# Attention scores from one float32 product instead of three float32r products of split halves

## What was changed

k is stored once in float32, q of the tile is copied once into a buffer by ScalarE, and each column group of the scores is one float32 matmul. The low parts, VectorE's and GpSimd's operations that made them and the two semaphores between high and low part go.

```diff
@@ -1506,8 +1506,8 @@
         cols = sb("cols", [128, 3, KC])
         rows = {n: sb(n + "_rows", [P, D]) for n in ("bv", "bo", "m_b2")}
 
-        KT, V = sb("KT", [128, 2, HEADS, NODES], F32R), keep.self_in
-        q_parts = sb("q_parts", [128, 2, 2, HEADS, P], F32R)
+        KT, V = sb("KT", [128, HEADS, NODES]), keep.self_in
+        q_cur = sb("q_cur", [128, 2, HEADS, P])
         QT = keep.agg[:, 0:HEADS * NODES].rearrange("p (h n) -> p h n", h=HEADS)
         cond = sb("cond_cur", [COND_ROWS, 2, P], F32R)
         z, zT = sb("z", [P, 2, D]), sb("zT", [128, KC, W2P])
@@ -1543,11 +1543,10 @@
             sem(n) for n in ("qc", "S", "max", "neg", "P", "PT", "O", "inv", "att"))
         s_old = sem("old_x")
         s_blank, s_ch, s_cw = sem("blank"), sem("cond_w_high"), sem("cond_w")
-        s_qh, s_Kh = sem("q_high"), sem("K_high")
         s_e = [sem(f"turn{b}") for b in range(3)]
         s_aT, s_aTe, s_wo, s_x = (sem(n) for n in ("aT", "aTe", "wo", "x"))
         started = [*(s for s in st.values()), s_K, s_Ke, s_Q, s_Qe, s_V, s_Ve, s_h, s_he, s_m2, s_x2, s_qc, s_S, s_max, s_neg,
-                   s_P, s_PT, s_O, s_inv, s_att, *s_e, s_aT, s_aTe, s_wo, s_x, s_qh, s_Kh, s_ch, s_cw]
+                   s_P, s_PT, s_O, s_inv, s_att, *s_e, s_aT, s_aTe, s_wo, s_x, s_ch, s_cw]
         block = ctx.enter_context(nc.Block())
 
         def blocks(eng, body):
@@ -1626,12 +1625,6 @@
 
             def body(blk):
                 stage("a", rows["bo"], w_in["wo"], 32, blk, NT * blk)
-                with pool.Fori(0, PAIRS) as i:
-                    for u in range(2):
-                        c = NT * blk + 2 * i + u
-                        pool.wait_ge(s_qh, H + c + 1)
-                        pool.tensor_tensor(q_parts[:, u, 1, :, :], QT[:, :, at(2 * i + u, P)], q_parts[:, u, 0, :, :].bitcast(F32),
-                                           ALU.subtract).then_inc(s_qc, 1)
                 stage("m", rows["m_b2"], w_in["mlp"], 48, blk, NT * blk)
 
             pool.memset(cond_raw[:, :, :], 0.0).then_inc(s_blank, 1)
@@ -1675,9 +1668,9 @@
                         act.wait_ge(s_K, H + c0 + 2 * i + half + 1)
                         for h in range(2):
                             head = 2 * half + h
-                            ins = act.activation(KT[:, 0, head, at(i, W2P)], pair_half[:, half, h * W2P:(h + 1) * W2P], ACT.Identity,
+                            ins = act.activation(KT[:, head, at(i, W2P)], pair_half[:, half, h * W2P:(h + 1) * W2P], ACT.Identity,
                                                  bias=cols[:, 1, head:head + 1])
-                        ins.then_inc(s_Kh, 1)
+                        ins.then_inc(s_Ke, 1)
 
                 with act.Fori(0, PAIRS - 1) as i:
                     back(i, lambda: conds(i + 1))
@@ -1687,7 +1680,7 @@
 
                 def queries(i, u):
                     act.wait_ge(s_S, H + HEADS * (c0 + 2 * i + u - 1))
-                    act.activation(q_parts[:, u, 0, :, :], QT[:, :, at(2 * i + u, P)], ACT.Copy).then_inc(s_qh, 1)
+                    act.activation(q_cur[:, u, :, :], QT[:, :, at(2 * i + u, P)], ACT.Copy).then_inc(s_qc, 1)
 
                 def exponent(i, u, h):
                     q = HEADS * (c0 + 2 * i + u) + h
@@ -1814,10 +1807,8 @@
                     q = HEADS * c + h
                     pe.wait_ge(s_qc, H + c + 1)
                     pe.wait_ge(s_max, H + q)
-                    for mine, other in ((0, 0), (0, 1), (1, 0)):
-                        for at0, n in SCORE:
-                            mm = pe.matmul(score[:, at0:at0 + n], q_parts[:, u, mine, h, :], KT[:, other, h, at0:at0 + n],
-                                           start=(mine + other == 0), stop=(mine == 1))
+                    for at0, n in SCORE:
+                        mm = pe.matmul(score[:, at0:at0 + n], q_cur[:, u, h, :], KT[:, h, at0:at0 + n], start=True, stop=True)
                     mm.then_inc(s_S, 1)
 
                 def slots(i, first, last):
@@ -1949,14 +1940,6 @@
                 dve.sem_inc(gate, 1)
 
                 def back(i, more):
-                    for half in range(2):
-                        dve.wait_ge(s_Kh, H + c0 + 2 * i + half + 1)
-                        for h in range(2):
-                            head = 2 * half + h
-                            ins = dve.scalar_tensor_tensor(KT[:, 1, head, at(i, W2P)], pair_half[:, half, h * W2P:(h + 1) * W2P],
-                                                           cols[:, 1, head:head + 1], KT[:, 0, head, at(i, W2P)].bitcast(F32),
-                                                           ALU.add, ALU.subtract)
-                        ins.then_inc(s_Ke, 1)
                     if more:
                         front_a(i + 1)
                     for half in range(2):
```

## What the kernel has to compute

```python
q = (x @ wq + bq).reshape(N, H, Dh) * Dh ** (-0.5)      # N = 1250, H = 4, Dh = 128
k = (x @ wk + bk).reshape(N, H, Dh)
v = (x @ wv + bv).reshape(N, H, Dh)
scores = jnp.einsum('ehd,ehd->eh', q[src], k[dst])
smax = jax.ops.segment_max(scores, src, num_segments=N)
ex = jnp.exp(scores - smax[src])
denom = jax.ops.segment_sum(ex, src, num_segments=N)
attn = ex / denom[src]
out = jax.ops.segment_sum(attn[:, :, None] * v[dst], src, num_segments=N)
return out.reshape(N, D) @ wo + bo
...
for i in range(NUM_BLOCKS):                             # 4 blocks
    y = _cond_layer_norm(x, cond, ...)
    y = _sparse_attention(y, src, dst, wq[i], ...)
    x = x + y
    y = _cond_layer_norm(x, cond, ...)
    y = relu(y @ m_w1[i] + m_b1[i]) @ m_w2[i] + m_b2[i]
    x = x + y
```

## Where the time went without the edit

| what | before |
|---|---|
| median of three runs | 4364.73 us |
| span of the profiled execution | 4374.8 us |
| PE busy | 3442.3 us (79%) |
| DVE busy | 2166.8 us (50%) |
| ACT busy | 1438.1 us (33%) |
| POOL busy | 1261.6 us (29%) |
| score matmuls (L1819), records | 1440, busy 320.8 us |
| products with v (L1850), records | 3200, busy 376.2 us |
| low part of q on POOL (L1633) | 40 operations, busy 46.5 us |

### Its profile

One profiled execution on the slowest core, in us unless ns is written; L12 is line 12 of the kernel. 1 busy time (PEld: TensorE's weight loads), 2 busy tenths in 40 slices (PEclk: granted clock), 3 DMA queues, 4 the chain that ended last, 5 costly groups with the idle time before them and its releaser, 6 DMA issues. The chain is left out here.

```text
span 4374.8 us, 53242 instructions
## 1 busy us (share of the span) xinstructions
PE 3442.3 (79%) x16000; PEld 2323.7 (53%) x16001; DVE 2166.8 (50%) x3988; ACT 1438.1 (33%) x1822; POOL 1261.6 (29%) x1100
## 2 busy tenths in 40 slices
PE   5598898889767775566048998999989998899754
PEld 2243444444355552244036885688667876688522
DVE  1165666556566663446634653456435553465422
ACT  0167576767623332222211321133112321132111
POOL 0276666666244442233310002100110011000222
PEclk9888889888888887678569998999999999999867
DMA  2345545554333320243320011000100010000125
GB/s 76 86 132 151 148 144 152 150 151 142 106 118 119 117 108 26 57 129 100 114 85 18 29 37 44 0 35 23 45 24 29 24 51 24 18 29 20 35 80 162
DMA packets 208682, 343.56 MB, mean 79 GB/s; under 512 B 72781, under 2 KB 86383, under 8 KB 208580
## 3 DMA queue, kind: packets, MB, share of 16 engines
q1 hardware_dynamic: 105972, 223.35, 15.0%
q0 software_dynamic: 90880, 106.08, 9.1%
q10 hardware_dynamic: 11728, 12.84, 1.0%
HBM read 251.94 MB, written 89.83 MB: 78 GB/s over the span
## 5 line engine op out<-in xcount | busy, mean ns | idle before, releaser
L466 PE MATMUL p_B<-w,pre 128*125 128x512 f32 x1280 | 588.3, 619 | 6.8 <-DVE pre L485 6.8
L1695 ACT ACTIVATE b_area<-b_area,b_neg 125x1250 f32<-125x1250 f32 x160 | 214.1, 1338 | 662.2 <-DVE b_neg L1989 662.2
L466 PEld LDWEIGHTS p_B<-w,pre 128*125 128x125 f32 x1280 | 248.1, 197 | 327.2 <-issue 321.5
L1850 PE MATMUL b_bank<-self_in,b_probT 125*125 125x128 f32 x3200 | 376.2, 273 | 2.4 <-DVE b_area L2022 2.4
L1850 PEld LDWEIGHTS b_bank<-self_in,b_probT 125*125 125x125 f32 x3200 | 364.9, 188 | 20.5 <-issue 20.5
L1986 DVE CUSTOM_DVE_ANT_0 b_area<-b_bank,b_area 125x1250 f32<-125x1250 f32 x160 | 233.5, 1459 | 242.5 <-PE b_bank L1819 214.1
L1819 PE MATMUL b_bank<-b_KT,b_q_parts 128*125 128x512 f32 (+1 forms) x1440 | 320.8, 368 | 32.5 <-DVE b_top L1986 28.1
L1633 POOL TENSOR_TENSOR b_q_parts<-agg,b_q_parts 128x500 fp32r<-128x500 f32 x40 | 46.5, 1161 | 903.2 <-ACT b_q_parts L1690 903.2
L550 POOL TENSOR_TENSOR msg_parts<-msg_cur,msg_parts 125x512 fp32r<-125x512 f32 x147 | 197.5, 1348 | 301.9 <-ACT msg_parts L644 301.9
L1774 PE MATMUL b_bank<-b_zT,b_area 128*128 128x250 f32 x1280 | 278.5, 378 | 4.9 <-ACT b_zT L1654 4.9
L1620 POOL TENSOR_TENSOR b_rstd<-b_var,minus_half 125x1 f32<-125x1 f32 x80 | 54.9, 686 | 777.2 <-DVE b_var L90 777.2
(11 more groups left out here) (306 smaller groups left out, 6106.8 us busy)
## 6 DMA issues: line engine op xcount, KB each, us to landing
msg_cur<-messages SPq DMA_DIRECT2D x196, 250.0 KB
messages<-pre SPq DMA_DIRECT2D x40, 1000.0 KB
b_area<-log_counts SPq DMA_DIRECT2D x40, 610.4 KB
f_w<-in_L_ffn_w ACTq DMA_DIRECT2D x24, 512.0 KB
f_rows<-expert_rows SPq DMA_DIRECT2D x27, 392.0 KB
expert_results<-f_result SPq DMA_DIRECT2D x27, 392.0 KB
attr<-in_attr_T SPq DMA_DIRECT2D x80, 125.0 KB, 9.4
expert_rows<-no_rows SPq DMA_DIRECT2D x40, 206.0 KB
```

What stands on the lines that cost most here:

```text
L466: mm = pe.matmul(pB[:, j, :], pre1[:, 1 - u, k, j * P:(j + 1) * P], w2[:, k, :], start=(k == 0), stop=(k == KC - 1))
L1695: act.activation(prob[:, h % 2, :], prob[:, h % 2, :], ACT.Exp, bias=neg[:, h % 2, :], accum_out=den[:, h % 2, :]).then_inc(s_P, 1)
L1850: mm = pe.matmul(att_sum[:, h * DH:(h + 1) * DH], probT[:, h % 2, t, :], V[:, t * D + h * DH:t * D + (h + 1) * DH], start=(t == 0), stop=( ...
```

## A guess before measuring

The prediction took TensorE to bound the attention stage, so a slot costs TensorE's own time. From 4364.7 us it added 59 us for 160 slots and took off 2 us for block starts: 4422 us, range 4402 to 4438.

## On the chip

Slower: a run takes 1.3% more time than it did.

The changed kernel took 4431.35 us (median of four runs, 4426.88 to 4433.5). Its ratio to the kernel before is 1.0132, with a 95% interval from 1.0116 to 1.0148, so 51 to 65 us slower. The plain difference of medians depends on which runs of the kernel before stand beside it: with the first four (median 4366.24 us) it is 65 us, with the 13 later ones that the experiments use (4373.41 us) it is 58 us.

A forecast was written before the change was run, and what follows sets the result against it.

The forecast's parts named there:

- The step to the slot's price: Attention stage: scores go from 1.73 us to 2.10 us, so each slot grows by 0.37 us, 160 slots by 59 us.
- the price before: Attention slot before: nine float32r score matmuls take 1.73 us, from their first weight load to that of the transposes.
- 2 us were granted for it: Starts of blocks: 2 us taken off the kernel time; relief of the other engines was said to hardly pay.
- about 1 us sooner: Projections: VectorE can begin the next pair's normalisation about 1 us sooner, but TensorE reaches that only after the products for v.
- The counter-case: Scores: six records at 0.19 us each, 1.15 us; slot loses 0.58 us, kernel 4272 us; faster by over 0.3%: 0.04.
- The total, 4422 us: Whole kernel: 4364.7 + 59 - 2 = 4422 us, range 4402 to 4438; chance of slower by over 0.3%: 0.92.

## Afterwards

### Why the prediction was right

The main cause is TensorE's time for float32 columns. In the attention stage TensorE is busy without a gap (60.00 of 60.00 us, before and after, at the full granted clock), so every microsecond of a slot's matmuls is paid 160 times. A set of scores (1250 columns) costs three float32r products of 0.575 us, 1.73 us in all, before and one float32 product of 2.10 us after, and the slot (one head of one tile of rows) went from 5.01 to 5.38 us. With the products alone changed, and all splits still made, the kernel took 4431.15 us, the same as the whole change (4431.35 us).

**The step to the slot's price held, in part by luck.** The forecast took the 0.43 us of a 512-column float32 record from another float32 product of the same stage, scaled it to 226 columns, counted two records to a product and came to 2.10 us, 0.37 us a slot and 59 us in all. Measured: 0.43 us a record, 0.19 us for the short one, 0.37 us a slot (5.38 less 5.01), and 59.5 us more between the first and last score matmul. That the short record could be scaled by its columns was shown by cutting the same 1250 columns into ten records: 2.11 us, and a kernel of 4433.16 us.

The luck is in the price before, 1.73 us. The forecast read it from one weight load to another and set it against a sum of matmul steps. Taken alike, the two sets differ by less: 0.29 us by their loads (1.73 and 2.02) and 0.30 us from the first score matmul to the first transpose (1.80 and 2.10). The slot nevertheless grew by 0.37 us, because the first matmul of a float32r set starts 0.08 us sooner after the products with v than a float32 one does (2.11 us after their start, and 2.19) and its own first step is longer by as much (0.31 us, later ones 0.23 to 0.24). What three float32r products really cost a slot was shown by leaving two of them out: the slot fell from 5.01 to 3.85 us, 0.58 us a product, so 1.73 us was the right figure, though the forecast had not shown that.

The Trainium skill says in "FP8 and Floating Point Precision" (TensorE Precision Notes) that a true float32 product takes four passes through the array. By that page an estimate for 1250 columns, at one column a clock and 2.4 GHz, is 4 x 1250 / 2.4 = 2083 ns; the trace agrees with 2.10 us in the sum, but it lists a product as two records and shows no single pass.

**The removal of the low parts gave nothing that could be measured, where 2 us were granted for it.** With the splits gone and the scores made as three float32r products of unsplit operands, the kernel took 4371.18 us beside 4373.41 us of before (ratio 0.9985 to 1.0009), and between first and last score matmul 1655.0 us beside 1654.8. The reason was rightly seen: TensorE's 64 matmuls for k and q run on as one stretch (14.77 us before, 14.52 after), so it does not wait for VectorE's low part of k. One size was off. VectorE was to start the next pair's normalisation about 1 us sooner; in the first pair of a stage it starts 14.45 us sooner (7.50 us after the stage's opening operation, before 21.95). The forecast counted VectorE's own work on the low part and not its wait for ScalarE's halves of k, behind which the normalisation stood. It made no difference, because the transposes that use the result stand behind the products for v in TensorE's order and came 33.25 us after that operation, before 33.50.

**The counter-case did not come about.** It had the six records run at the 0.19 us pace of the nine and the kernel end at 4272 us. A 512-column float32 record of the scores steps by 0.43 us, as one of the product with wo does. Nor was 0.19 us a pace of the nine: it was their mean, with steps of 0.23 to 0.24 us for 512 columns and 0.10 us for 226.

**The total, 4422 us, lies 9 us under the median.** Nearly all of this is in the number that the forecast started from, not in the price of the change. It started from 4364.73 us, the median of three runs of the kernel before; 13 later runs of the same kernel have a median of 4373.41 us, and its single runs lie anywhere from 4363.01 to 4384.67 us. Against the 13 the change costs 58 us, where 57 were forecast, and in the trace 59.5 us against 59. How the runs of one kernel come to differ was not looked into; in the profiled executions the part outside the first and last score matmul varies between 2704 and 2723 us, while the part inside repeats to 0.2 us for equal products.

### What to carry to other kernels

Where TensorE is the bound, count what it streams, not the number of matmuls: one float32 product of 1250 columns (2.10 us) cost more than three float32r products together (1.73 us), since a float32r product cost only 0.575 us. Work taken from engines that TensorE does not wait for, here 80 us on VectorE and GpSimd by the page, was worth nothing measurable. The price of a replaced matmul is best read from a record of the same kind in the same stage, by the step from one weight load to the next, not by the recorded duration, which overlaps its neighbour. Read both forms by the same measure, and check the sum against the whole slot: a set of records can shift a little of its time onto its neighbours. And start from many runs of the kernel before: the median of three lay 8.7 us under that of 13 here, nearly the whole error of the forecast.

### What the runs showed of the hardware that was not expected

Idle time that the load queue shows as "issue" need not be a cost. Six float32 records had 0.24 us of it ahead of most loads, ten shorter ones had none, and both took 2.1 us.

A weight load of 0.19 us does not hold float32r matmuls to that pace: those of 226 columns step by 0.10 us, those of 512 by 0.23 to 0.24.

A stage that was made lighter lost a part of its gain to the clock. With a third of the score matmuls left, TensorE ran the first slots of the attention stage at a granted clock of 0.58 (the mean from 2377 to 2385 us, with 0.50 up to 2382.80), after 7.34 us of idle time; in the kernel before the same stretch had 0.74, after 6.38 us of idle time. The slots there cost more for it: the first three of each of the four stages gave 5.8 us together in place of 13.9. Between the first and the last score matmul the kernel gained 172.7 us where 160 slots of 3.85 us for 5.01 make 185.
